# Pixel axis of the deformable stage cut from 128 to 112 columns

### What does this kernel compute?

```
# layer 0, 16 images of 128 channels x 56 x 56
x  = x + dwconv3(x)
qkv = layernorm(x) @ qkv_w + qkv_b            # 49 windows of 8 x 8 pixels
idx = top_k(mean(q) @ mean(k).T, 4)           # 4 windows for each window
o  = softmax(q @ k[idx]) @ v[idx]             # 4 heads
x  = x + (o + dwconv5(v)) @ wo + bo
x  = x + gelu(layernorm(x) @ w1) @ w2
# layer 1, G = 8 groups of 16 channels, 9 taps: 72 samples per pixel
feat_up = resize(feat_s, (B, C, 56, 56))
of   = relu(w_off @ [relu(w_fsm @ gated x), 2 * feat_up])
dy, dx, mask = split(conv3(of, w_offmask) + b)      # 3 x 72 values per pixel
val  = mask * bilinear(feat_up at (y + ky + dy, x + kx + dx))
out  = relu(w_dcn @ val + b_dcn) + x
```

### What was edited?

The pixel axis holds 2 x 56 = 112 columns wherever pixels lie on the free axis: `hats`, the stored sample columns, the turned samples `valt`, the deform matmul and its result `rt`. ScalarE drops the 8 unused columns of each half when it copies out of PSUM. The weights of the windows' matmuls become 64 x 56, and write 56 of each 64 output partitions; the rest of the window banks is zeroed once. The moving side of those matmuls stays at 80 columns.

```
+PX = 2 * W
-        hats = sb("hats", [128, HR, GP, TP])
+        hats = sb("hats", [128, HR, GP, PX])
-    pxd = nc.dram_tensor("sample_columns", (4, S, TP), F32, kind="Internal").ap()
+    pxd = nc.dram_tensor("sample_columns", (4, S, PX), F32, kind="Internal").ap()
         # pxs, valt, rt: TP -> PX as well
+        def pixels(turned):
+            return turned.rearrange("p (h x) -> p h x", x=XP)[:, :, 0:W]
         # windows
-                        for part in range(2 if SPLIT else 1):
+                        for part in range(2):
                             row = 2 * t + k // 3 + part
-                            m = slice(XP * part, XP * part + XP) if SPLIT else slice(0, TP)
-                            last[h] = pe.matmul(o[m], hat[:, m],
+                            last[h] = pe.matmul(o[XP * part:XP * part + W], hat[:, W * part:W * (part + 1)],
         # deform
-                    mm = pe.matmul(bm[:, 216:344], wdcn[:, k, :], valt[t % 2][:, k, :], ...)
+                    mm = pe.matmul(bm[:, 216:216 + PX], wdcn[:, k, :], valt[t % 2][:, k, :], ...)
         # copy_columns
-                act.activation(pxs[t % 2][:], bm[0:S, 344:472], ACT.Copy).then_inc(s_pxc, 1)
+                act.activation(pxs[t % 2][:].rearrange("p (h x) -> p h x", x=W), pixels(bm[0:S, 344:472]), ACT.Copy).then_inc(s_pxc, 1)
         # copy_samples
-                act.activation(valt[t % 2][:, 2 * p:2 * p + k, :], bank[:, 0:k, SPARE:SPARE + 128],
+                act.activation(valt[t % 2][:, 2 * p:2 * p + k, :].rearrange("p k (h x) -> p k h x", x=W),
+                               bank[:, 0:k, SPARE:SPARE + 128].rearrange("p k (h x) -> p k h x", x=XP)[:, :, :, 0:W],
         # relu
-                act.activation(rt[t % 2][:], bm[:, 216:344], ACT.Relu, bias=col(BD)).then_inc(s_rt, 1)
+                act.activation(rt[t % 2][:], bm[:, 216:216 + PX], ACT.Relu, bias=col(BD)).then_inc(s_rt, 1)
         # finish (GpSimd)
-                pool.tensor_tensor(x, x, rt[t % 2][:].rearrange("p (h w) -> p h w", w=XP)[:, :, 0:W],
+                pool.tensor_tensor(x, x, rt[t % 2][:].rearrange("p (h w) -> p h w", w=W),
         # VectorE, once at the start
+            for n in range(2):
+                dve.memset(hb[n][:], 0.0)
```

More of the change, by code:

```diff
@@ L243, in build @@
         fx = sb("fx", [128, G, FXR, CG])
-        hats = sb("hats", [128, HR, GP, TP])
+        hats = sb("hats", [128, HR, GP, PX])
         pxy = [sb(f"pxy{s}", [128, 3 * S]) for s in range(4)]
-        pxs = [sb(f"pxs{s}", [S, TP]) for s in range(2)]
+        pxs = [sb(f"pxs{s}", [S, PX]) for s in range(2)]
         tmpf = sb("tmpf", [128, S])
@@ L252, in build @@
         val = [sb(f"val{s}", [128, S * CG]) for s in range(2)]
-        valt = [sb(f"valt{s}", [128, KK, TP]) for s in range(2)]
-        rt = [sb(f"rt{s}", [128, TP]) for s in range(2)]
+        valt = [sb(f"valt{s}", [128, KK, PX]) for s in range(2)]
+        rt = [sb(f"rt{s}", [128, PX]) for s in range(2)]
         xb = [sb(f"xb{s}", [128, 2, W]) for s in range(4)]
@@ L1054, in deform @@
                 for k in ks:
-                    mm = pe.matmul(bm[:, 216:344], wdcn[:, k, :], valt[t % 2][:, k, :], start=(k == 0), stop=(k == KK - 1))
+                    mm = pe.matmul(bm[:, 216:216 + PX], wdcn[:, k, :], valt[t % 2][:, k, :], start=(k == 0), stop=(k == KK - 1))
                 if part == 1:
```

### Where does the old version spend its time?

One profiled execution on the slowest core, in us unless ns is written; L12 is line 12 of the kernel. 1 busy time (PEld: TensorE's weight loads), 2 busy tenths in 40 slices (PEclk: granted clock), 3 DMA queues, 4 the chain that ended last, 5 costly groups with the idle time before them and its releaser, 6 DMA issues.

```text
span 12576.3 us, 500764 instructions
## 1 busy us (share of the span) xinstructions
PE 10447.2 (83%) x187900; PEld 7892.3 (63%) x187900; DVE 7811.8 (62%) x11602; ACT 9056.2 (72%) x19604; POOL 6684.0 (53%) x6048
## 2 busy tenths in 40 slices
PE   3678888888888888888888888888888888882888
PEld 2346666666666666666666666666666666661677
DVE  6456657566666756666675666667566666751754
ACT  1357777777777777777777777777777777772778
POOL 0025555656555564655556465555646555566577
PEclk8789999999999999999999999999999999996998
DMA  4235555545555555555555555555455455551454
GB/s 135 57 87 123 127 124 126 125 122 124 125 125 125 127 122 126 124 124 126 126 124 124 128 124 125 128 125 126 119 127 125 122 126 124 124 124 41 121 134 122
DMA packets 1841852, 1512.11 MB, mean 120 GB/s; under 512 B 1004384, under 2 KB 1377376, under 8 KB 1836960
## 3 DMA queue, kind: packets, MB, share of 16 engines
q1 hardware_dynamic: 1834468, 1474.31, 47.5%
q0 software_dynamic: 4608, 2.37, 0.1%
HBM read 1297.68 MB, written 178.25 MB: 117 GB/s over the span
## 4 chain that ended last, share of the span: by engine, by line
PE 45%; DVE 12%; issue 11%; ACT 10%; DVEq 8%; SPq 5%; POOLq 3%; DMA 2%; POOL 2%; ACTq 1%
PE windows L1041 10%; PE bank_small L998 7%; PE bank_small L1055 5%; DVE bank_post L1550 5%; DVEq L1549 5%; PE windows L1015 4%; PE bank_post L969 3%; DVE prod L1606 3%; PE bank_scores L915 3%; ACT hats L1258 2%; DVEq L1535 2%; PE bank_scores L924 2%; ACT hats L1262 2%; PE bank_post L965 2%; SPq L535 1%
## 5 line engine op out<-in xcount | busy, mean ns | idle before, releaser
L1606 DVE TENSOR_TENSOR prod<-windows,wy 128x640 f32<-128x640 f32 x4032 | 3292.3, 820 | 2796.5 <-PE windows L1015 2037.1
L695 POOL TENSOR_TENSOR prod<-prod 128x768 f32<-128x768 f32 x1344 | 2464.8, 1834 | 4027.3 <-DVE prod L1606 4025.7
L1041 PEld LDWEIGHTS windows<-fx,hats 64*64 64x64 f32 x129024 | 2647.1, 138 | 1410.6 <-issue 1306.4
L1041 PE MATMUL windows<-fx,hats 64*64 64x80 f32 x129024 | 3307.3, 242 | 184.9 <-issue 65.8
L1258 ACT ACTIVATE hats<-hats,cst 128x512 f32<-128x512 f32 x4032 | 2875.3, 713 | 326.3 <-DMA hats<-sample_columns 274.0
L1262 ACT ACTIVATE hats<-hats 128x512 f32<-128x512 f32 x4032 | 2509.2, 622 | 0.5
L1550 DVE SCALAR_TENSOR_TENSOR bank_post<-xpad,lepw,bank_post 128x448 f32<-128x448 f32 x2688 | 1850.0, 688 | 222.5 <-issue 1.3
L998 PE MATMUL bank_small<-wom,ofp 128*128 128x216 f32 x8064 | 1752.9, 354 | 60.6 <-ACT rt L1311 59.9
L697 POOL TENSOR_TENSOR prod<-prod 128x384 f32<-128x384 f32 x1344 | 1485.8, 1106 | 192.9 <-issue 1.6
L700 POOL TENSOR_TENSOR val<-prod 128x384 f32<-128x384 f32 x1344 | 1440.8, 1072 | 268.6 <-issue 229.2
L998 PEld LDWEIGHTS bank_small<-wom,ofp 128*128 128x128 f32 x8064 | 1434.7, 194 | 116.6 <-issue 77.9
(11 more groups left out here) (196 smaller groups left out, 12166.0 us busy)
## 6 DMA issues: line engine op xcount, KB each, us to landing
hats<-sample_columns SPq DMA_DIRECT2D x2688, 336.0 KB
ksel<-k_windows SPq DMA_DIRECT2D x3136, 32.0 KB
vsel<-v_windows SPq DMA_DIRECT2D x3136, 32.0 KB
fx<-map_columns SPq DMA_DIRECT2D x64, 420.0 KB
xpad<-in_x SPq DMA_DIRECT2D x17, 1568.0 KB, 11.5
q_windows<-qb SPq DMA_DIRECT2D x112, 224.0 KB, 3.4
k_windows<-kb SPq DMA_DIRECT2D x112, 224.0 KB, 3.9
v_windows<-vb SPq DMA_DIRECT2D x112, 224.0 KB, 3.2
```

Source lines behind the costliest of these rows:

```text
L695: pool.tensor_tensor(v[:, :, 0:n], v[:, :, 0:n], v[:, :, n:2 * n], ALU.add)
L1041: last[h] = pe.matmul(o[m], hat[:, m], fx[XP * h:XP * h + XP, g, row:row + WR, :].rearrange("p r c -> p (r c)"), start=True, stop=True)
L1606: dve.tensor_tensor(o, x, w.unsqueeze(3).to_broadcast([128, 2, CP * WR, CG]), ALU.mult).then_inc(s_wm, 1)
```

### What were the times without the change?

| What | Before |
|---|---|
| Median of 3 runs | 12588.55 us (12582.88 to 12598.67) |
| Profiled execution: time, span | 12578.14 us, 12576.3 us |
| TensorE matmul (PE) busy | 10447.2 us, 83% |
| ScalarE (ACT) busy | 9056.2 us, 72% |
| VectorE (DVE) busy | 7811.8 us, 62% |
| GpSimd (POOL) busy | 6684.0 us, 53% |
| Mean granted TensorE clock | 0.926 |
| DMA traffic | 1512.11 MB |

### Did it help?

Faster: a run takes 0.78% less time than it did.

The changed kernel takes 12494.0 us, the median of 4 runs (12469.43 to 12499.66), against 12585.72 us before (12562.21 to 12598.67, 4 runs). The ratio is 0.9922 with a 95% interval of [0.9906, 0.9938]: 0.78% faster, or 98 us (0.0078 x 12585.72). The chance went to the right side and the time lies in the range, 36 us above the forecast of 12458.

What follows compares the result with a forecast made beforehand. No single engine was taken to bound the kernel (TensorE 45% of the chain, VectorE with queue and issue about 31%, ScalarE 10%). Terms 45 + 74 + 40 = 159 us, less about a fifth, gave 130 us: 12458 us, between 12340 and 12570.

Steps and rivals of the forecast that it cites:

- The hat steps, forecast 45 us: ScalarE's two hat steps: 45 to 65 ns less per pair, 360 to 520 us busy; roughly 9% of about 500 us on chain.
- The deform matmul, forecast 74 us: TensorE's deform matmul: at 0.8 ns per column, 16 fewer save 13 of 111 ns, 12% of 629 us on the chain.
- The windows' weights, forecast 40 us: TensorE's windows matmuls, 1258 us of chain: loaded weights shrink by an eighth, moving columns stay; between nothing and 157 us, 40 taken.
- the upper case of 157 us: Windows' matmuls on TensorE: the gain if loading the weights sets the pace, on 10% of the chain, 1258 us.
- The way to the slow side: Windows' 56-column array tiles stop running beside neighbours: 32 matmuls take 2.05 us, not 0.71; time near 18000 us; slower 0.05.
- The transfers, called "a little": Spread of the sample columns: fewer bytes help small waits on that transfer (39.9 us in 1500 us) a little; no price.
- Given back, a fifth: About a fifth of the summed 159 us taken off because VectorE's chain then ends later waits, leaving 130 us.

### Why was the prediction right on the side and wrong in its terms?

The main cause of the 0.78% is ScalarE's two hat steps, which run over 448 elements instead of 512. With these steps alone shortened the kernel took 12517.97 us against 12595.72, a ratio of 0.9941 [0.9926, 0.9957]; with everything changed but these steps it kept only 0.28% (ratio 0.9972 [0.9963, 0.9982]).

**The hat steps, forecast 45 us, measured 74.** The mechanism was right, and so was the busy time, 431 us within the forecast 360 to 520. Mis-sized was the share that counts. The forecast took the lines' 2% of the chain each and multiplied by how much shorter they become, 9%. Measured, 74 of 431 us reached the end, 17%. A likely reading is that ScalarE runs its work in program order, so that the softmax, normalization and MLP steps behind a hat step come earlier too, and their gain is not booked on the hat lines. No run took this apart, and the chain's shares cannot show it: ScalarE held 10% before and 8% after, but 10% again in a kernel with the same short steps whose deform matmuls streamed fewer columns still. Where 83% went is in part visible: with the steps alone shortened, ScalarE waits 144 us longer for VectorE's products before it copies turned samples (896.0 to 1040.4 us) and 41 us longer for the maxima before the softmax. The Trainium skill, "ScalarE: Activation LUTs", section "What ACT_TABLE_LOAD costs", gives 0.833 ns per element beside a fixed part; by it 64 elements fewer save an estimated 53 ns, and the trace agrees with 53 ns on both steps (713 to 660 and 622 to 569).

TensorE's granted clock moved with the time. It averaged 0.926 in 23 runs of the kernel before, 0.931 with the hat steps alone shortened and 0.932 after the whole change. By mean clock and span, TensorE stood at the lower of its two levels (1.2 and 2.4 GHz) for about 1860 us in the trace before (2 x 0.074 x 12576) and 1700 us after (2 x 0.068 x 12498). At a clock of 0.930 one run before took 12552 us, and two with the hat steps shortened took 12519 and 12522. So some of the 74 us shows at equal clock, and some may come through the clock; what raised the clock, and how much it gave, no run separates.

**The deform matmul, forecast 74 us, measured nothing.** This was the largest term and the step that failed. It read 0.81 ns per moving column from two rows, 111 ns at 128 columns and 182 ns at 216, and drew the line on to 112. With the deform matmul and its copies alone at 112 columns the ratio was 0.9999 [0.9986, 1.0011], and ten matmuls took 1.10 us instead of 1.11. With eight of the ten at 56 columns the block still took 1.05 us, so there is a floor near 105 to 110 ns per matmul that moving columns do not lower. All those matmuls load 128 weight columns each, and their loads start 111 ns apart with 128 and with 56 moving columns (eight in 0.97 us in both traces, the last 0.19 us long). That points to the load as the floor, but no run changed the weights of this matmul. The Trainium skill, "TensorE: Matmul & The Clock Gate", section "LDWEIGHTS (loading the stationary operand)", puts a load at columns / 1.2 ns, an estimated 107 ns for 128 columns, and the trace agrees with 111 ns from load to load. The trap was that 128 moving columns stream for about as long as the floor lasts, so the row at 128 columns could not show which of the two it measured.

**The windows' weights, forecast 40 us, measured about 16.** The time of a slot's 32 matmuls stayed at 0.71 us, where a pace set by loading would have taken off an eighth, 0.09 us; so the loads do not set it, and the upper case of 157 us was far off. With the weights alone cut to 56 columns the ratio was 0.9987 [0.9978, 0.9996], and these matmuls lost 26 us of modelled busy time (3307.3 to 3281.0). The way to the slow side, tiles of 56 columns that no longer run beside their neighbours, did not happen: the same 0.71 us shows it. How the smaller weights give their 16 us stays open.

**The transfers, called "a little" and not priced, about 19 us.** With the smaller transfers and the 112-column deform side alone left the ratio was 0.9985 [0.9975, 0.9994]; the deform side alone had 0.9999 [0.9986, 1.0011], so the transfers' own share is not clear of the noise. The forecast looked for this gain in the hat steps' wait for the transfer. That wait was 274.0 us over the whole span before, 293.4 us in the changed kernel, 254.1 us with smaller transfers and long hat steps, and 272.1 us when the windows' weights were smaller as well. Single traces differ by as much as the gain, so whether it lies in that wait stays open.

**Given back, a fifth.** The terms summed to 159 us, a fifth was given back for later waits on VectorE, the forecast was 130 us, and 98 came. Parts measured apart, 74 + 16 + 19, give 109 us, and the whole lies near it, so a further correction of a fifth is not seen: the longer waits on VectorE are already in the 74. That the forecast came so close is in part luck. A hat term too small by 29 us and transfers priced at nothing stood against a deform term too large by 74 us, a windows term too large by 24 us, and the 29 us given back.

### What carries over to other kernels?

Before a price per moving column is carried below the smallest shape in the trace, look for a second limit that costs as much at that shape: here 128 moving columns cost nearly the same as a floor that stayed, most likely the load of 128 weight columns, and only the moving columns became fewer. Shortening an engine that is off most of the chain can give back more than its lines' share of the chain: 74 us here against 45, perhaps because what stands behind the shortened step comes earlier. When an operand shrinks, look first at the length of whole blocks in the trace (0.71 us, 1.11 us), not at the busy sums.

### What did the runs show of the hardware that was not expected?

The windows' matmuls, four 64-row tiles beside each other, took the same 0.71 us for 32, 22 ns each, with 56 weight columns as with 64. Ten deform matmuls, eight of them with 56 moving columns, took 1.05 us against 1.11 us with 128 each, and the weight loads of eight took 0.97 us in both cases. A strided hat step of 8 pieces of 56 elements cost the same as one run of 448 elements (659 against 660 ns, 569 against 569 ns).
